# Attention and mixture-of-experts layer on one core: weights split one period earlier, last loads on two queues, fillers for TensorE, last projection three tiles behind

## What was changed

Each part moves or reorders work; nothing of what is computed changes.

- The last expert's weights are split one period earlier: its high part in period 7 and its low part in period 8 (counted from 0), each right behind the one of the expert before.
- Six fillers on TensorE ahead of the last batch's router products.
- The last projection of a tile runs three iterations behind its first products instead of two, with three buffers for `hT`; the weighting on VectorE moves with it.
- The last loads of results: the second choice's of batches 5 to 7 are issued by ScalarE, the first choice's still by SyncE.
- Fillers behind the last tile 30 instead of 36; in the last norms `last_bias` of a batch stands ahead of the aggregation of the next.

```diff
--- before.py
+++ after.py
@@ -145,7 +145,7 @@
         xt_lo = [sb(f"xt_lo{i}", [P, 2 * P], F32R) for i in range(2)]
         silu_r = [sb(f"silu_r{i}", [P, H]) for i in range(2)]
         hid_r = [sb(f"hid_r{i}", [P, H]) for i in range(2)]
-        hT = [sb(f"hT{i}", [P, H]) for i in range(2)]
+        hT = [sb(f"hT{i}", [P, H]) for i in range(3)]
         ysb = [sb(f"ysb{i}", [P, D]) for i in range(YR)]
 
 
@@ -221,7 +221,7 @@
         assert max(CAP) // P * (E - 1) <= 256 and FIRST + 2 <= B
         PAIRS = -(-NT // 2)
         LAST_AT = GT[0] + 7
-        WARM = 36
+        WARM = 30
 
         def ok(a):
             return 0 <= a < B
@@ -284,8 +284,8 @@
                     sp.wait_ge(rows_stored[i], 16 * K * C * len(range(i, GROUPS[q][-1] + 1, 2)))
 
             def load_results(b):
-                for k in range(K):
-                    done = half_loaded if b == FIRST and k == 0 else batch_loaded[b]
+                for k in range(K if b in GROUPS[0] else 1):
+                    done = half_loaded if b == FIRST else batch_loaded[b]
                     sp.dma_start(y_in[k][:, b, :, :], ys_view[k, b]).then_inc(done, 16)
 
             def results_landed(n):
@@ -501,8 +501,10 @@
                     x1_high(i - 1)
                 if ok(i):
                     copy(av[:, :], pA[:, 0:P], av_done, i + 1, av_copied)
-                if i <= E:
+                if i < E:
                     split_weights(i - 1 if i else SH)
+                if i == E - 1:
+                    split_weights(E - 1)
                 if ok(i):
                     copy(mix[:, :], pA[:, 3 * P:4 * P], mix_done, i + 1, mix_copied)
 
@@ -513,9 +515,9 @@
                 act.activation(silu_r[j % 2][:, :], r_gu[j % 3][:, 0:H], ACT.Silu).then_inc(rsilu_done, 1)
 
             def copy_hT(j):
-                if j >= 2:
-                    act.wait_ge(ry_done, j - 1)
-                copy(hT[j % 2][:, :], r_hT[j % 2][:, 0:H], hT_done, j + 1, hT_copied)
+                if j >= 3:
+                    act.wait_ge(ry_done, j - 2)
+                copy(hT[j % 3][:, :], r_hT[j % 2][:, 0:H], hT_done, j + 1, hT_copied)
 
             def last_norm(b, c):
                 act.wait_ge(nb3_done, b + 1)
@@ -532,6 +534,12 @@
                 b, c = last_step(j, 8)
                 if b is not None:
                     last_norm(b, c)
+
+            ys_view = ys_dram.rearrange("(k b c p) d -> k b p c d", k=K, b=B, c=C)
+            for i in range(YR):
+                act.wait_ge(y_stored[i], 16 * len(range(i, NT, YR)))
+            for b in GROUPS[1]:
+                act.dma_start(y_in[1][:, b, :, :], ys_view[1, b]).then_inc(batch_loaded[b], 16)
             for b in GROUPS[1]:
                 for c in range(C if b < B - 1 else C // 2):
                     last_norm(b, c)
@@ -817,8 +825,10 @@
                     count_tiles(1)
                 if i >= 1 and ok(i + 1):
                     normalise(i + 1)
-                if 1 <= i <= E + 1:
+                if 1 <= i <= E:
                     weights_low(i - 2 if i > 1 else SH)
+                if i == E:
+                    weights_low(E - 1)
                 if i == 1:
                     stats_x(5)
                     make_tri()
@@ -885,11 +895,13 @@
                     last = dve.bn_stats(stats3[:, b, c, :], base[:, b * C + c, :])
                 last.then_inc(st3_done, 1)
 
-            def last_var(b):
+            def last_aggr(b):
                 dve.wait_ge(st3_done, b + 1)
                 for c in range(C):
                     last = dve.bn_aggr(mv3[:, b, c, :], stats3[:, b, c, :])
                 last.then_inc(mv3_done, 1)
+
+            def last_var(b):
                 dve.wait_ge(mv3_done, b + 1)
                 dve.tensor_scalar(vareps3[:, b, :], mv3[:, b, :, 1], EPS, None, ALU.add).then_inc(ve3_done, 1)
 
@@ -900,14 +912,14 @@
 
             read_upto(1)
             mark_passed(1)
-            for j in range(NT + 2):
+            for j in range(NT + 3):
                 if j < NT:
                     routed_product(j)
                 if j == 0:
                     read_table(1)
                     pack_experts(1)
-                if j >= 2:
-                    weighted(j - 2)
+                if j >= 3:
+                    weighted(j - 3)
                 if j < NT and j % 2 == 0 and j // 2 + 1 < PAIRS:
                     xt_low(j // 2 + 1)
                 b, step = last_step(j, 0)
@@ -918,6 +930,7 @@
                 if step == 2:
                     last_stats(b)
                 if step == 3:
+                    last_aggr(b)
                     last_var(b)
                 b, step = last_step(j, 4)
                 if step == 3:
@@ -930,9 +943,10 @@
                 else:
                     whole_sum_pe(b)
                 last_stats(b)
-                last_var(b)
                 if b > FIRST:
                     last_bias(b - 1)
+                last_aggr(b)
+                last_var(b)
             last_bias(B - 1)
 
             for c in range(C // 2, C):
@@ -1091,9 +1105,9 @@
                                          w_raw[:, SH, WD + h * P:WD + (h + 1) * P], start=h == 0, stop=h == HH - 1)
                 last.then_inc(ysh_done, 1)
 
-            def keep_clock(n):
+            def keep_clock(n, bank=py):
                 for _ in range(n):
-                    pe.matmul(py[:, 0:P], ident[:, :], ident[:, :], start=True, stop=True)
+                    pe.matmul(bank[:, 0:P], ident[:, :], ident[:, :], start=True, stop=True)
 
             def turn_rows(m):
                 if m == 0:
@@ -1186,6 +1200,9 @@
                 if ok(i):
                     weigh_x(i)
                     context(i)
+                if i == B:
+                    pe.wait_ge(mix_copied, B)
+                    keep_clock(6, pA)
                 if ok(i - 1):
                     route(i - 1)
                 if ok(i):
@@ -1212,11 +1229,11 @@
                     pe.wait_ge(ysb_done, j - 1)
                 for h in range(HH):
                     wd = w_raw[:, bass.ds(e, 1), WD + h * P:WD + (h + 1) * P].rearrange("p e w -> p (e w)")
-                    last = pe.matmul(r_y[j % 2][:, 0:D], hT[j % 2][:, h * P:(h + 1) * P], wd, start=h == 0, stop=h == HH - 1)
+                    last = pe.matmul(r_y[j % 2][:, 0:D], hT[j % 3][:, h * P:(h + 1) * P], wd, start=h == 0, stop=h == HH - 1)
                 last.then_inc(ry_done, 1)
 
             tiles_up_to(1)
-            for j in range(NT + 2):
+            for j in range(NT + 3):
                 if 0 < j < NT:
                     routed_up(j, experts[j])
                 if j == 1:
@@ -1225,8 +1242,8 @@
                     words[1] = load_experts(1)
                 if j + 1 < NT:
                     name_expert(j + 1)
-                if j >= 2:
-                    routed_down(j - 2, experts[j - 2])
+                if j >= 3:
+                    routed_down(j - 3, experts[j - 3])
                 if j < NT and j % 2 == 0 and j // 2 + 1 < PAIRS:
                     turn_rows(j // 2 + 1)
                 if 1 <= j <= NT:
```

## The computation

```
xn  = layernorm(x) * gamma + beta
q, k, v = split(xn @ w_qkv);  q = q / sqrt(32);  k = softmax(k, over tokens)
context = einsum('bnhd,bnhe->bhde', k, v)
attn = einsum('bhde,bnhd->bnhe', context, q) @ w_out + b_out + x
x1  = layernorm(x + attn)

logits = x1 @ w_router.T                    # 8 experts
topw, topi = top_k(softmax(logits), 2);  topw = topw / sum(topw)
shared = (silu(x1 @ sg.T) * (x1 @ su.T)) @ sd.T
routed = sum over the 2 chosen e of topw[e] * (silu(x1 @ Wg[e].T) * (x1 @ Wu[e].T)) @ Wd[e].T
out = layernorm(x1 + routed + shared)
```

## Baseline

| what | value |
|---|---|
| time, median of 3 runs | 293.27 us (291.65 to 295.78) |
| the profiled execution's own time | 291.1 us |
| its span | 289.4 us |
| mean granted TensorE clock | 0.975 of full speed |
| PE busy | 253.8 us (88%) |
| VectorE (DVE) busy | 187.3 us (65%) |
| GpSimd (POOL) busy | 172.2 us (60%) |
| ScalarE (ACT) busy | 156.9 us (54%) |
| L851 hid_r, L857 ysb, L748 xt_lo (every second tile), mean | 422, 342, 424 ns |
| norm of one batch between the tiles: two sums L867, L874; four L885; four L891; L894; L898 | 0.68, 0.68; 0.87; 0.38; 0.17; 0.16 us |
| scatter L422, mean busy | 1.00 us |
| loads rows<-ys_dram, from issue to landing, median | 4.1 us |
| last shared projection L1090 (16 records), at 128.04; the one before, at 112.83 | 3.39 us; 2.05 us |
| rates: granted clock from 120 to 128 us, from 128 to 135 us, from 135 to 264 us | 0.91, 0.76, 1.00 |
| six last loads issued by SyncE from 267.49 us, last landing | 276.65 us |

### Its profile

One profiled execution on the slowest core, in us unless ns is written; L12 is line 12 of the kernel. 1 busy time (PEld: TensorE's weight loads), 2 busy tenths in 40 slices (PEclk: granted clock), 3 DMA queues, 4 the chain that ended last, 5 costly groups with the idle time before them and its releaser, 6 DMA issues.

```text
span 289.4 us, 6280 instructions
## 1 busy us (share of the span) xinstructions
PE 253.8 (88%) x1558; PEld 195.5 (68%) x1558; DVE 187.3 (65%) x786; ACT 156.9 (54%) x365; POOL 172.2 (60%) x212
## 2 busy tenths in 40 slices
PE   7668989998999998748999999999999999997740
PEld 7446677766777686646777777777777777776710
DVE  3978988786878877445545555545556888862360
ACT  2225848686765757453555555555555567674031
POOL 3532277777776866767656656556555688885040
PEclk9999999999999999788999999999999999999995
DMA  6994021212212123654223223222216863220732
GB/s 198 353 361 82 0 75 40 78 35 88 64 60 66 55 76 112 157 134 116 66 82 80 73 77 82 71 80 83 73 42 195 226 166 106 71 74 9 219 108 73
DMA packets 42658, 30.43 MB, mean 105 GB/s; under 512 B 4824, under 2 KB 39262, under 8 KB 42624
## 3 DMA queue, kind: packets, MB, share of 16 engines
q1 hardware_dynamic: 38080, 21.56, 27.4%
q0 software_dynamic: 4544, 8.47, 9.1%
HBM read 15.35 MB, written 13.47 MB: 100 GB/s over the span
## 4 chain that ended last, share of the span: by engine, by line
PE 45%; issue 4%; DMA 3%; POOL 2%; ACT 2%; DVE 1%; SPq 1%; ACTq 0%; POOLq 0%; DVEq 0%
PE bank L1215 15%; PE bank L1126 6%; PE bank L1127 6%; PE bank L1128 6%; PE bank L1204 5%; PE bank L1105 3%; DMA rows<-ys_dram 2%; POOL ys_dram L422 2%; SPq L289 1%; PE bank L1090 1%; ACT x_all L522 1%; DMA ys_dram<-ysb,xin 1%; PE bank L1243 1%; ACT rows L461 1%; PE bank L1067 1%
## 5 line engine op out<-in xcount | busy, mean ns | idle before, releaser
L422 POOL DMA_INDIRECT ys_dram<-ysb,xin x78 | 78.0, 1000 | 45.4 <-issue 24.0
L370 POOL DMA_INDIRECT xs_dram<-rows,pos x64 | 65.1, 1017 | 29.3 <-issue 17.8
L851 DVE TENSOR_TENSOR hid_r<-bank,silu_r 128x256 f32<-128x256 f32 x78 | 33.0, 422 | 42.5 <-ACT silu_r L513 42.5
L1215 PEld LDWEIGHTS bank<-w_raw,hT 128*128 128x128 f32 x312 | 40.7, 190 | 28.2 <-issue 28.1
L1215 PE MATMUL bank<-w_raw,hT 128*128 x312 | 54.9, 298 | 1.5 <-ACT hT L446 1.5
L354 POOL TENSOR_TENSOR rstd<-vareps,neg_half 128x4 f32<-128x4 f32 x24 | 25.5, 1062 | 34.3 <-DVE vareps L559 16.8
L446 ACT ACTIVATE hT<-bank 128x256 f32<-128x256 f32 x78 | 29.9, 384 | 22.1 <-PE bank L1204 21.1
L1126 PE MATMUL bank<-w_hi,xt_hi 128*128 x78 | 37.7, 484 | 4.6 <-issue 3.8
L513 ACT ACTIVATE silu_r<-bank 128x256 f32<-128x256 f32 x78 | 29.9, 383 | 19.6 <-PE bank L1128 19.6
L1127 PE MATMUL bank<-w_hi,xt_lo 128*128 x78 | 30.8, 395 | 0.0
L1128 PE MATMUL bank<-w_lo,xt_hi 128*128 x78 | 30.7, 393 | 0.0
(11 more groups left out here) (162 smaller groups left out, 483.3 us busy)
## 6 DMA issues: line engine op xcount, KB each, us to landing
xin<-xs_dram SPq DMA_DIRECT2D x78, 65.0 KB, 2.0
rows<-ys_dram SPq DMA_DIRECT2D x16, 256.0 KB, 4.1
w_raw<-experts_in SPq DMA_DIRECT2D x9, 384.0 KB, 7.1
x_all<-x_in SPq DMA_DIRECT2D x8, 256.0 KB, 5.8
rows<-rows SPq DMA_DIRECT2D x8, 256.0 KB, 2.8
out<-x_all SPq DMA_DIRECT2D x7, 256.0 KB
ys_dram<-ysb,xin POOLq DMA_INDIRECT x78, 2.7
xs_dram<-pad_rows SPq DMA_DIRECT2D x16, 65.0 KB, 3.3
```

What stands on the lines that cost most here:

```text
L370: pool.indirect_dma_start(xs_dram[group_of(a)][:, :], bass.IndirectOffsetOnAxis(pos[a % 2][:, c, k:k + 1], 0), rows[k][:, g, :], None).the ...
L422: pool.indirect_dma_start(ys_dram[:, :], bass.IndirectOffsetOnAxis(xin[j % XR][:, IDX:IDX + 1].bitcast(U32), 0), ysb[j % YR][:, :], None, ...
L851: dve.tensor_tensor(hid_r[j % 2][:, :], r_gu[j % 3][:, H:GU], silu_r[j % 2][:, :], ALU.mult).then_inc(rhid_done, 1)
L1215: last = pe.matmul(r_y[j % 2][:, 0:D], hT[j % 2][:, h * P:(h + 1) * P], wd, start=h == 0, stop=h == HH - 1)
```

## Measured

Change in run time: -4.8%.

| | before | changed |
|---|---|---|
| median time | 294.44 us (4 runs, with one beside the changed kernel) | 280.26 us (278.08 to 280.64, 4 runs) |
| ratio, 95% interval | | 0.9515 (0.9423 to 0.9608) |
| profiled execution; span | 291.1 us; 289.4 us | 280.09 us; 278.4 us |
| mean granted TensorE clock | 0.975 | 0.967 |

What follows compares the result with a forecast made beforehand. The prediction took TensorE to bound the routed phase and summed 293.3 - 4.4 (start) - 8.6 (tiles) + 2.5 (first sum) - 0.8 (end) = 282.0 us; it predicted 281.5 us, range 276.5 to 287 us.

Steps and rivals of the forecast that it cites:

- Start of the tiles: Start of the routed phase: the tiles start about 4.2 us earlier if the clock holds, else about 3; 4.4 us taken off.
- A tile: Steady tiles: with the projection three behind, each takes 0.12 to 0.21 us less, mean 0.165, over 52 tiles 8.6 us.
- The last 24 tiles: From iteration 54 on: VectorE needs 1.71 us a tile, so the 1.74 us a tile there hardly fall.
- Given back at the first sum: Results of batch 0: their load comes later against shorter iterations, so VectorE waits for the first sum; about 2.5 us lost.
- The slower outcome: Near 297 us: projection's loads stay exposed (0 instead of 8.6), VectorE waits 1.5 us for GpSimd's roots in five batches; slower 0.03.
- The end: After the tiles: 0.8 us gained from the six last loads, the reordered bias included.
- Two queues: The six last loads: limited more by transfer than by issue, stores compete; within the 0.8 us for the end.

## Looking back

### Why the time came near the forecast although two terms of its sum were off

The kernel got faster, from 294.4 to 280.3 us (ratio 0.9515, 0.9423 to 0.9608), for one main cause: with the last projection three tiles behind, TensorE no longer waits in every tile for ScalarE's copy to `hT` with the projection's weight load exposed behind it. A steady tile fell from 1.65 to 1.46 us. With the projection and its weighting alone put back to two tiles behind, third buffer kept, a tile took 1.65 us again and the kernel 288.3 us: 8.0 us of the gain. The second cause is the last expert's weights, made before they are needed: put back alone, that part cost 3.1 us (283.4 us), and 4.45 us from batch 6's shared projection to the end in the traces.

Point by point:

- **Start of the tiles, forecast 4.4 us earlier.** The forecast: with its weights made a period earlier the first routed product comes ahead of the last shared projection, and the clock holds. From batch 6's shared projection to tile 1's first product it was 18.93 us before and 14.48 us after: 4.45 us. Both halves came as forecast: TensorE no longer stands idle for 3.77 us ahead of the first product, and the shared projection behind it takes 2.05 instead of 3.39 us. Behind the 3.77 us of idle time the mean granted clock was 0.76 from 128 to 135 us; after the change it was 1.00. The Trainium skill, "TensorE: Matmul & The Clock Gate", section "Part 1: The HAM clock gate", says that "the default state is throttled, and activity releases the throttle". The trace agrees: 0.76 behind the idle stretch, 1.00 without it. The split itself cost nothing: the second low part ran on VectorE in a gap of 0.75 us ahead of `x_lo`, the low part of batch 7's `x1`, which started 3.86 us after batch 6's projection before and 3.84 us after the change.
- **A tile, forecast 0.165 us shorter.** The forecast: three behind, the projection's weights are loaded while the last up product runs, and not in the open behind the copy to `hT`. The mechanism was right, the term too small: 1.65 - 1.46 = 0.19 us. Both kinds of tile gained it: most often 1.56 us before and 1.36 us after without transposes of new rows, 1.77 and 1.58 us with them. Before, the load started 0.14 to 0.15 us after the end of the copy in all 32 tiles read between 150 and 205 us, mostly 0.3 us or more after the start of the last up product. Now it starts within 0.01 us of that product in all 35 tiles read there. The Trainium skill, the same page, section "Part 2: What happens when you issue a matmul", says that weight loads are pulled ahead of matmuls in flight, among others when they go to the background weight buffer, while the matmuls keep their order. The trace agrees, once the load's own data are there: load and product both at 182.97 us.
- **The last 24 tiles, forecast not to gain.** This step failed. It held VectorE to need 1.71 us a tile there, as a sum of the rows' durations, and so the 1.74 us of a tile hardly to fall. But these durations overlap: `hid_r` takes 0.42 us and the next operation starts 0.34 us after it. From 222 to 245 us VectorE was busy for 20.65 us of 23 with 15.4 tiles, 1.34 us a tile, and the tiles took 1.49 us, against 30.00/18.2 = 1.65 us from 226 to 256 us before. The 1.74 us taken for a tile near the end was an artefact too: its window, 235 to 264 us, reached into the last two iterations, which have fewer matmuls. From 235 to 256 us it was 21.00/12.8 = 1.64 us, and the last 8 us held 41 records.
- **Given back at the first sum, forecast 2.5 us.** The forecast: the first results loaded between the tiles come later against the shorter iterations, and VectorE waits for them. It did. VectorE waited 2.76 us for the first loaded results, and one tile took 4.46 us instead of 1.49 us, 2.97 us more. Moving those sums two tiles later removed that wait, but only 0.7 us of it arrived at the last weighting and 1.9 us at the last store, since VectorE then waited 3.11 us for GpSimd's last root. The slower outcome that was named, VectorE waiting 1.5 us for GpSimd's roots in each of five batches, so exists in a small form: in the changed kernel it was 0.25, 0.45 and 1.25 us.
- **The end, forecast 0.8 us faster.** This step failed, with the wrong sign: from the last weighting to the end it was 4.25 us slower. The forecast counted the split loads and the reordered norms and put two things at nothing. The first is GpSimd, 2.80 us. It needs 1.28 us from store to store when it never waits (0.98 us and 0.30 us between), and four stores and a root, one batch's share, take it 6.15 to 6.64 us, where four tiles of 1.49 us take 5.96 us. So it no longer catches up, and the last store starts 3.92 us after the last weighting instead of 1.12 us. The second is the clock: the 30 fillers ended 4.8 us before the results landed, the granted clock fell to 0.57, and eight sums took 6.71 us. With 50 fillers they took 3.93 us, the stretch from the last store to the end fell by 2.66 us, and the kernel took 277.6 us. So this cost more than the 1.45 us by which that stretch grew: without it the stretch is 23.04 us against 24.25 us before the change, 1.2 us shorter, which is near the 0.8 us forecast for the loads and norms.
- **Two queues.** The forecast that the last loads are limited more by transfer than by issue held: with 50 fillers, one queue and two gave 277.3 and 277.6 us, the DMA engines were busy 0.99 and 0.97 of the time over 5 us ahead of the sums, and the trace has the last landing 1.1 us sooner with two. The Trainium skill, "DMA: Bandwidth & Descriptors", section "Issuing engines are not separate DMA queues", says that issuing from several engines saves only the sequencer's time to issue. The trace agrees roughly: issuing took 1.5 us on each of two queues instead of 3.27 us on one.

The forecast of 281.5 us came within 1.3 us of the median, and that closeness is luck, because the errors cancel: from tile 1 to the last weighting 12.1 us net were gained where 6.1 us were forecast, and the end lost 4.25 us where a gain of 0.8 us was forecast. The slower outcome that was put near 297 us adds up, by its own terms, to 282.0 + 8.6 + 7.5 = 298.1 us.

### To carry to other kernels

In a software pipeline, look in the steady timeline for a weight load that starts a fixed time after a copy, not together with the matmul before it: there one more stage of distance pays in every iteration. Then ask two things of the faster loop: which waits were sized in iterations and are now shorter in time (loads, fillers), and which helper engine, here GpSimd at 1.28 us a store, has no slack left. Sum the distances between starts and not the durations of the rows when an engine's need for one iteration is worked out.

### What was not expected of the hardware

- VectorE's rows overlap: 0.42 us long, 0.34 us to the next start, so a sum by durations is too high for these small operations.
- Idle time ahead of fillers makes the fillers last longer: 30 of them took 9.37 us behind 3.35 us of idle time (granted clock 0.50 at first) and 6.96 us behind 0.45 us of it (clock 1.00). The slower ones, without intent, reached to within 1.5 us of the landing of the results.
- Nearly the same idle time can cost the clock in one execution and not in another: behind 1.74 us at the first sum it was granted at 0.50 from 214 to 216 us, and two tiles took 1.3 us longer; behind 1.68 and 1.79 us, in kernels that differ from it only after the last tile, it stayed at 1.00.
- Splitting six loads over two queues brought the last landing forward by 1.1 us of 9.0 us, in one trace of each.
